# First 16 tiles gathered from x, 16 node blocks finished inside the loop of a two-layer graph network

## What was changed

The indices of groups 0 and 1 are loaded first of all, and GpSimd gathers their 16 tiles from x itself, without waiting for the stored table; VectorE normalizes these gathered rows into the slots. From group 4 on a group's indices are loaded as soon as its slot has been read, ahead of its other loads. The loop is cut in two after group 72, by which all edges into nodes below 2048 have been summed (one more check chooses the path): there 16 blocks are transposed, normalized and split into buffers of their own. After the last group nine blocks are transposed, the products with the first 16 blocks' parts run, the 16 blocks are transposed once more for the last addition, and the products with the other nine follow. The descriptor scratch goes from 8192 to 4096 bytes.

```diff
-HALVES = ((0, 9), (9, BLOCKS))
+EB = 16
+ROOTS = 3
+HALVES = ((0, EB), (EB, BLOCKS))
+SPLIT_ROUNDS = 18
+SPLIT = 4 * SPLIT_ROUNDS
...
+RAW = 2
+RAW_VARIANCE, RAW_STEPS = 6, 12
...
+        raw = [work[:, k * RAW * TG * F:(k + 1) * RAW * TG * F].rearrange("p (t f) -> p t f", f=F) for k in range(3)]
+        raw_stat = work[:, 3 * RAW * TG * F:3 * RAW * TG * F + 4 * RAW * TG].rearrange("p (k t) -> p k t", k=4)
...
+        parts_early = sb("parts_early", [P, EB, PARTS], FP16)
+        h_early = sb("h_early", [P, EB, F], F32)
...
-        sq_1 = nodes(y2[:, :, :].rearrange("p a b -> p (a b)")[:, 0:NF])
-        parts = hot.bitcast(FP16)[:, 0:BLOCKS * PARTS].rearrange("p (b f) -> p b f", f=PARTS)
+        h_parts = (h_early, h_1[:, EB:BLOCKS, :])
+        sq_parts = (nodes(oh_k_half1[:, 0:EB * F]), nodes(y2[:, :, :].rearrange("p a b -> p (a b)")[:, 0:(BLOCKS - EB) * F]))
+        turned_ps = (nodes(mlp_ps[:, 0:EB * F]), nodes(ps[:, 5, 0:(BLOCKS - EB) * F]))
+        again_ps = nodes(ps[:, 6, 0:EB * F])
+        parts = (parts_early, hot.bitcast(FP16)[:, 0:(BLOCKS - EB) * PARTS].rearrange("p (b f) -> p b f", f=PARTS))
...
-        def every_group(eng, step):
+        CENTRED_STEP = 3
+
+        def every_group(eng, step, split=None, step_after=None):

             step(0, 0, 1, True, False)
             rounds = (GROUPS - 2) // 4
-            with eng.Fori(0, rounds) as i:
+            with eng.Fori(0, SPLIT_ROUNDS if split else rounds) as i:
                 for k in range(1, 5):
                     step(4 * i + k, k % 4, i + 1 + k // 4, False, False)
+            if split:
+                split()
+                with eng.Fori(SPLIT_ROUNDS, rounds) as i:
+                    for k in range(1, 5):
+                        (step_after or step)(4 * i + k, k % 4, i + 1 + k // 4, False, False)
             for g in range(4 * rounds + 1, GROUPS):
                 step(g, g % 4, g // 4 + 1, False, g == GROUPS - 1)
...
+            def load_indices(g, slot):
+                sp.dma_start(idx_sb[:, slot, :], src[:, bass.ds(g * TG, TG)]).then_inc(idx_landed[slot], 16)
+
             def load(g, slot, wait):

                 if wait:
+                    sp.wait_ge(scaled_ready, g - 3)
+                    load_indices(g, slot)
                     sp.wait_ge(layer1_ready, g - 3)
-                    sp.wait_ge(scaled_ready, g - 3)
-                    sp.wait_ge(terms_ready, 2 * g - 6)
                 sp.dma_start(rad_sb[:, slot, :], rad[bass.ds(g, 1), :, :].rearrange("a p n -> (a p) n")
                              ).then_inc(rad_landed[slot], 16)
-                sp.dma_start(idx_sb[:, slot, :], src[:, bass.ds(g * TG, TG)]).then_inc(idx_landed[slot], 16)
+                if wait:
+                    sp.wait_ge(terms_ready, 2 * g - 6)
+                elif g >= RAW:
+                    load_indices(g, slot)
                 sp.dma_start(sh_sb[:, slot, :, :], sh[bass.ds(g, 1), :, :].rearrange("a p (t c) -> (a p) t c", c=4)
                              ).then_inc(sh_landed[slot], 16)

+            for g in range(RAW):
+                load_indices(g, g)
...
-            pool.wait_ge(h_stored, 16)
-
-            def gather(slot, use, tiles):
+
+            def gather(slot, use, tiles, first_step):
                 pool.wait_ge(idx_landed[slot], 16 * use)
+                if first_step and slot == RAW:
+                    pool.wait_ge(h_stored, 16)
                 pool.sem_inc(gathers_start, 1)
                 for t in range(tiles):
+                    to, table = h_src[:, slot, t, :], h_table
+                    if first_step and slot < RAW:
+                        to, table = raw[0][:, slot * TG + t, :], x
                     nc.gpsimd.indirect_dma_start(
-                        h_src[:, slot, t, :], None, h_table,
+                        to, None, table,
                         bass.IndirectOffsetOnAxis(ap=idx_sb[:, slot, t:t + 1], axis=0)).then_inc(sources_landed[slot], 16)
...
-            def layer1(g, slot, use, first_of_all=False):
+            def layer1(g, slot, use, first_of_all=False, early_done=False):
                 pe.wait_ge(rad_landed[slot], 16 * use)
+                if early_done:
+                    pe.wait_ge(second_step, CENTRED_STEP)
                 if not first_of_all:
                     pe.wait_ge(silu2_ready, 2 * g)
...
+            def turn_blocks(to, b0, b1):
+
+                for b in range(b0, b1):
+                    m = nc.tensor.transpose(to[:, b - b0, :], agg_t[:, b * P:(b + 1) * P], ident_w[0:F, 0:F])
+                m.then_inc(x1_ready, 1)
+
+            def turn_early():
+                pe.wait_ge(aggregate_added, SPLIT + 1)
+                pe.wait_ge(silu2_ready, 2 * SPLIT + 4)
+                turn_blocks(turned_ps[0], *HALVES[0])
+
+            def step_after(g, slot, use, first_step, last):
+                step(g, slot, use, first_step, last, early_done=True)
...
-            with pe.If(dense(pe)):
-                every_group(pe, step)
-                aggregate(GROUPS - 1, 0)
-                aggregate(GROUPS - 1, 1)
-                turn(GROUPS - 1)
-            with pe.Else():
+            def second_layer(part):
+
+                k0, k1 = HALVES[part]
+                pe.wait_ge(parts_ready, part + 1)
+                for b in (*range(BLOCKS - 2), BLOCKS - 1, BLOCKS - 2):
+                    cols = min(P, N - b * P)
+                    closes = part == 1 and (b % BB == BB - 1 or b == BLOCKS - 2)
+                    for k in range(k0, k1):
+                        m = nc.tensor.matmul(result_ps(b)[0:cols], counts[:, k, b * P:b * P + cols],
+                                             parts[part][:, k - k0, :], start=(b % BB == 0 and k == 0),
+                                             stop=(closes and k == BLOCKS - 1))
+                    if closes:
+                        m.then_inc(sums_ready, 1)
+
...
-            pe.wait_ge(layer0_done, 1)
-            for half, (b0, b1) in enumerate(HALVES):
-                for b in range(b0, b1):
-                    m = nc.tensor.transpose(ps[:, half, (b - b0) * F:(b - b0 + 1) * F], agg_t[:, b * P:(b + 1) * P],
-                                            ident_w[0:F, 0:F])
-                m.then_inc(x1_ready, 1)
...
-                for part, (k0, k1) in enumerate(HALVES):
-                    pe.wait_ge(parts_ready, part + 1)
-                    if part == 0:
-                        pe.wait_ge(x1_copied, 2)
-                    for b in (*range(BLOCKS - 2), BLOCKS - 1, BLOCKS - 2):
-                        cols = min(P, N - b * P)
-                        closes = part == 1 and (b % BB == BB - 1 or b == BLOCKS - 2)
-                        for k in range(k0, k1):
-                            m = nc.tensor.matmul(result_ps(b)[0:cols], counts[:, k, b * P:b * P + cols],
-                                                 parts[:, k, :], start=(b % BB == 0 and k == 0),
-                                                 stop=(closes and k == BLOCKS - 1))
-                        if closes:
-                            m.then_inc(sums_ready, 1)
...
+            with pe.Else():
+                every_group(pe, step, turn_early, step_after)
+                aggregate(GROUPS - 1, 0)
+                aggregate(GROUPS - 1, 1)
+                turn(GROUPS - 1)
+                pe.wait_ge(layer0_done, 1)
+                turn_blocks(turned_ps[1], *HALVES[1])
+                second_layer(0)
+                turn_blocks(again_ps, *HALVES[0])
+                second_layer(1)
...
+            act.wait_ge(raw_step, RAW_VARIANCE)
+            nc.scalar.activation(raw_stat[:, 1, :], raw_stat[:, 3, :], ACT.Sqrt).then_inc(root_ready, 1)
...
-                act.wait_ge(sources_landed[slot], landed(g, use))
-                if not first_step:
+                if first_step:
+                    act.wait_ge(raw_step, RAW_STEPS)
+                else:
+                    act.wait_ge(sources_landed[slot], landed(g, use))
...
+            def root_of(k):
+                b0, b1 = HALVES[k]
+                nc.scalar.activation(checks[:, 10 + k:11 + k], checks[:, 9:10], ACT.Sqrt)
+                act.wait_ge(second_step, k * HALF_STEPS + VARIANCE_STEP - 1)
+                nc.scalar.activation(stat[:, 1, b0:b1], stat[:, 3, b0:b1], ACT.Sqrt).then_inc(root_ready, 1)
+
+            def early_root():
+                root_of(0)
+
+            with act.If(general(act)):
                 every_group(act, only_silu)
                 act.wait_ge(messages_stored, 16 * GROUPS)
-            nc.scalar.activation(checks[:, 9:10], checks[:, 8:9], ACT.Sqrt)
-            for k, (b0, b1) in enumerate(HALVES):
-                act.wait_ge(x1_ready, k + 1)
-                turned = nodes(ps[:, k, 0:(b1 - b0) * F])
-                nc.scalar.copy(x_1[:, b0:b1, 0:MUL], turned[:, :, 0:MUL])
-                nc.scalar.copy(x_1[:, b0:b1, MUL:F].rearrange("p b (w i) -> p b i w", i=3),
```

(158 more changed lines are left out.)

18 lines of the change are left out of this document (6 added, 12 removed).

## The computation

```python
edge_index = jnp.stack([src, dst])
h = jnp.maximum(_layernorm(x, axis=-1), 0.0)
x = x + _L0_gnn_ref(h, edge_index, edge_attr_4, edge_attr_8, 3125, L0_gnn_W1, L0_gnn_b1, L0_gnn_W2, L0_gnn_b2, L0_gnn_W3, L0_gnn_b3,
                    L0_gnn_Ws, L0_gnn_Wv)
h = jnp.maximum(_layernorm(x, axis=-1), 0.0)
x = x + _L1_gnn_ref(h, src, dst)
return x
```

## Where the time went without the edit

| | before |
|---|---|
| time, median of 3 runs | 1101.85 us (1101.73 to 1102.12) |
| time of the profiled execution | 1102.56 us |
| its span | 1100.7 us |
| TensorE matmul (PE) busy | 937.4 us (85%) |
| VectorE (DVE) busy | 926.4 us (84%) |
| ScalarE (ACT) busy | 737.6 us (67%) |
| GpSimd (POOL) busy | 782.1 us (71%) |
| DMA engines, mean busy share in the loop | 0.12 |

### One profiled run, no edit

One profiled execution on the slowest core, in us unless ns is written; L12 is line 12 of the kernel. 1 busy time (PEld: TensorE's weight loads), 2 busy tenths in 40 slices (PEclk: granted clock), 3 DMA queues, 4 the chain that ended last, 5 costly groups with the idle time before them and its releaser, 6 DMA issues.

```text
span 1100.7 us, 26623 instructions
## 1 busy us (share of the span) xinstructions
PE 937.4 (85%) x5791; PEld 409.5 (37%) x5791; DVE 926.4 (84%) x2336; ACT 737.6 (67%) x3059; POOL 782.1 (71%) x813
## 2 busy tenths in 40 slices
PE   5888888888888888888888888888888888888857
PEld 2333333333333333333333333333333333333337
DVE  7788888888888888889888888888888888888865
ACT  4577677667667766766776676677677667767740
POOL 2777777777777777777777777777777777777700
PEclk9999999999999999999999999999999999999989
DMA  4011111111111111111111111111111111111101
GB/s 96 15 20 20 17 19 19 18 18 19 18 17 19 19 18 18 19 19 17 19 18 18 18 18 19 17 18 19 17 18 19 19 17 19 19 17 19 16 3 19
DMA packets 69132, 21.74 MB, mean 20 GB/s; under 512 B 53806, under 2 KB 67104, under 8 KB 69104
## 3 DMA queue, kind: packets, MB, share of 16 engines
q0 software_dynamic: 25792, 13.26, 8.2%
q1 hardware_dynamic: 43312, 8.15, 4.1%
HBM read 20.52 MB, written 0.81 MB: 19 GB/s over the span
## 4 chain that ended last, share of the span: by engine, by line
POOL 67%; issue 25%; PE 3%; DVE 2%; POOLq 1%; DMA 1%; ACT 1%; DVEq 0%; SPq 0%; ACTq 0%
POOL h_src L364 67%; PE ps L549 2%; DMA h_table<-counts 0%; DMA counts<-x 0%; POOLq L362 0%; PE ps L470 0%; DMA h_src<-h_table,idx_sb 0%; POOLq L370 0%; POOLq L361 0%; POOLq L274 0%; POOLq L65 0%; PE ps L447 0%; ACT lhs L628 0%; ACT hot L611 0%; DVE stat L705 0%
## 5 line engine op out<-in xcount | busy, mean ns | idle before, releaser
L364 POOL DMA_INDIRECT h_src<-h_table,idx_sb x806 | 781.3, 969 | 262.8 <-issue 245.3
L470 PE MATMUL ps<-work,hot 128*40 128x344 f32 x1616 | 274.8, 459 | 1.3 <-ACT hot L618 0.4
L841 DVE TENSOR_TENSOR work<-ps,lhs 128x768 f32<-128x768 f32 x202 | 192.4, 952 | 27.9 <-PE ps L470 27.1
L447 PE MATMUL ps<-w_sb,y 64*128 64x256 f32 x1616 | 209.4, 379 | 0.0
L611 ACT ACTIVATE hot<-iota_w,cur 128x40 f32<-128x40 f32 x808 | 200.1, 329 | 0.0
L460 PE MATMUL ps<-hot 128*128 128x300 f16 x808 | 156.0, 295 | 47.1 <-ACT shared L640 46.2
L846 DVE TENSOR_TENSOR work<-ps,lhs 128x768 f32<-128x768 f32 x202 | 191.0, 945 | 0.0
L628 ACT ACTIVATE lhs<-h_src,sh_sb 128x32 f32<-128x32 f32 x808 | 181.9, 307 | 0.0
L582 ACT ACTIVATE y<-ps,b_sb 128x256 f32<-128x256 f32 x202 | 84.8, 471 | 119.8 <-PE ps L403 119.8
L637 ACT CAST counts<-ps 128x275 f32 x404 | 161.2, 399 | 5.5 <-PE ps L460 4.1
L447 PEld LDWEIGHTS ps<-w_sb,y 64*128 64x128 f32 x1616 | 155.1, 190 | 15.6
(11 more groups left out here) (108 smaller groups left out, 734.7 us busy)
## 6 DMA issues: line engine op xcount, KB each, us to landing
h_src<-h_table,idx_sb POOLq DMA_INDIRECT x806
packed<-rad SPq DMA_DIRECT2D x101, 32.0 KB
idx_sb<-src SPq DMA_DIRECT2D x101, 4.0 KB
sh_sb<-sh SPq DMA_DIRECT2D x101, 16.0 KB
counts<-src SPq DMA_DIRECT2D x1, 404.0 KB, 3.4
counts<-dst SPq DMA_DIRECT2D x1, 404.0 KB, 4.0
counts<-first SPq DMA_DIRECT2D x1, 404.0 KB, 5.2
h_table<-counts SPq DMA_DIRECT2D x1, 400.0 KB, 5.2
```

Source lines behind the costliest of these rows:

```text
L364: nc.gpsimd.indirect_dma_start(h_src[:, slot, t, :], None, h_table, bass.IndirectOffsetOnAxis(ap=idx_sb[:, slot, t:t + 1], axis=0)).then_i ...
L447: m = nc.tensor.matmul(tpw_ps[:, half, t * NTP:(t + 1) * NTP], y2[q, slot % 2, edges:edges + P], w3_sb[q, :], start=False, stop=(k == 1))
L470: m = nc.tensor.matmul(agg_ps[t % 2 * UPPER:t % 2 * UPPER + WG, :], oh_w[:, t, :], terms[:, t, 0:MV], start=(t < 2), stop=(t >= TG - 2))
L841: nc.vector.tensor_tensor(terms[:, ts, VEC:ROW].rearrange("p t (k w u) -> p t k w u", k=3, w=MUL), w[:, :, 0:192].rearrange("p t (k w u) - ...
```

## Measured

Faster: a run takes 0.97% less time than it did.

| | before | after |
|---|---|---|
| time, median | 1101.15 us | 1089.47 us |
| ratio after to before | | 0.9903 (95%: 0.9887 to 0.9919) |
| time of the profiled execution | 1102.56 us | 1088.93 us |
| its span | 1100.7 us | 1087.0 us |
| first gather starts | 19.1 us | 3.4 us |

The change is faster by 1%, about half of what was forecast (both columns were timed side by side, so the time of before differs a little from the one above). The last three lines add up to the two spans: the gathers begin 15.7 us earlier and the part behind them is 9.4 us shorter, but the gathers themselves take 11.4 us longer.

A forecast was written before the change was run, and what follows sets the result against it. The prediction took GpSimd's gathers to bound the loop. From 1101.85 us it took 14 for the start, added 1 for the consumers' delay and took 9 for the end: near 1079 us, between 1069 and 1091.

The forecast's parts named there:

- The early start: Start of the kernel: GpSimd's 17.6 us wait shrinks to an index load, moving the chain of gathers up by some 14 us.
- The end: Between last aggregate and layer two's first product: 16 blocks' products start after nine transposes, gaining 7 to 10 us.
- The scratch: Descriptor scratch: halving it should cost nothing, since no wait of GpSimd looks like a full ring.
- The consumers' delay: Start and middle of the loop: later consumers were charged 0 to 3 us at the start and about 0 in the middle.
- the stop in the middle: Finishing 16 blocks stops VectorE and TensorE for 10 to 15 us; GpSimd runs ahead meanwhile, so the charge is about 0.
- The slack: In the loop: ScalarE's waits for gathered rows, about 1.7 us a group, let the consumers give back stalls.
- strongest case against itself: Consumers' loop hardly shorter than the gathers' 10.2 us, delays of 8 and 13 us never caught up: about 1114 us; slower, chance 0.07.
- The delay at the start: Normalizing the 16 tiles delays VectorE's first group by an estimated 8 us, of which 0 to 3 us were charged.

## Afterwards

### Why the prediction was right about the start and the end and wrong in its sum

**The main cause.** The kernel gained 1%, 11.7 us, and not the 23 us forecast, because the change delays the engines that use the gathered rows (the consumers: ScalarE, VectorE and TensorE), these have hardly any slack to catch up with, and the gathers become slower while they lag. VectorE reached its first group 10.4 us later than before (44.4 instead of 34.0 us) and lost some 10 us more in the middle, and with 9.90 us a group of its own against 10.15 for a group of gathers before it won back only 0.25 us a group. ScalarE waited for rows in 23 of the 101 groups; in the others the consumers set the pace, and GpSimd's share of the chain that ended last fell from 67% to 19%.

Meanwhile the gathers took 1037.9 us from the first one's start to the last one's end instead of 1026.5. They lost more time under the two comparisons, fp16 instructions of VectorE with two SBUF operands (0.42 and 0.78 us) under which a gather that has just begun waits for the end: from group 6 on 25.0 us instead of 14.1. But these 11.4 us did not come off the gain in full. Carried on at its own pace (9.90 us a group up to the cut, 9.86 behind it), VectorE would by an estimate have come to the last group at 1042 us instead of 1046, however fast the gathers. So about 4 us go to the slower gathers alone, and about 7 the consumers' own loop would have cost anyway.

With the comparisons replaced by reductions of much the same length with one SBUF operand, the same change was worth 21.7 us (1086.66 to 1065.0 us), close to the forecast. That run does not part the two causes: the hold-ups went, and VectorE's own loop fell from 9.90 to 9.70 us a group as well.

**The early start: right in its time, not in its worth.** The prediction had the chain of gathers begin some 14 us earlier; it began 15.7 us earlier (19.1 to 3.4 us). But the changed kernel with the early start alone taken out took 1096.57 us against 1089.47, so it was worth some 7 us and not the 13 that the sum had for it.

**The end: right.** It forecast 7 to 10 us, since the products with 16 finished blocks need not wait for a normalization; the time behind the last aggregate, where it looked, fell from 36.7 to 28.7 us, 8.0 us. Behind the last gather it is 9.4 us, from 55.1 to 45.7.

**The scratch: right.** Half the descriptor scratch was to cost nothing; put alone into the kernel before, it gave 1101.29 us, ratio 1.0005 (0.9993 to 1.0017).

**The consumers' delay: wrong, and this is the step that failed.** The prediction charged 0 to 3 us for a late first group and 0 for the stop in the middle, because four slots take up a lag and a slack of 1.7 us a group gives it back. The slots did take it up: GpSimd's waits for slots and indices in the loop are 11, none longer than the pause of 0.3 us that stands behind every gather anyway. The slack failed, as the next paragraph shows: it is 0.25 us. And a lag has a price of its own that the prediction did not see. While the consumers wait for each group's rows, VectorE keeps step with the gathers, and a gather that begins under a comparison of the keys loses 0.22 us; while they lag, it loses 0.32, and the comparison of the lanes costs time too. So a group's gathers took 10.26 us from group 6 to 54, where the consumers lagged, and 10.09 from 62 to 74, where they did not. That a lag alone does it was shown on the kernel before, with VectorE's start put off by 19 us and nothing else changed: from group 6 to 27 the gathers lost 9.6 us instead of 3.8, and the kernel took 6.9 us longer, though the lag was gone by group 30 of 101. A part of the 6.9 is a wait of 2.8 us for an index load in that run.

**The slack: read wrong from the profile.** The prediction took ScalarE's wait for gathered rows, 1.7 us a group, as the speed at which the consumers would catch up. It is only that engine's idle time. From group 6 to 54 of the changed kernel, where no consumer waits for rows, a group took 9.90 us (103.0 to 578.0 us over 48 groups), against 10.15 for a group of gathers before: the slack is 0.25 us. So the lag of the start, 31.1 us at group 0, lasted until about group 60, and that of the middle some 20 groups more. The prediction's strongest case against itself, that the consumers' loop is hardly shorter than the gathers' 10.2 us, had the premise right; its 1114 us did not come, as the delays were caught up in the end. The delay at the start was also larger than thought, VectorE being 10.4 us later instead of 8: 3.0 of it are a longer pause after the check that chooses the path, 4.43 us instead of 1.46, where the pause of 3.1 us at the end disappeared. That this comes from the order of the two paths in the program was not tried. The stop in the middle was near the lower end of the 10 to 15 us estimated.

**The hold-up itself.** A gather that begins 0.03 us or more into a comparison of the keys loses what is left of it less 0.13 us: one that began 0.13 us into a comparison of 0.78 took 1.46 us instead of 0.94. The other way round, 161 comparisons of the changed kernel that began while a gather was running took 0.76 to 0.78 us, as always. The Trainium skill's page "SBUF — State Buffer", section "SBUF: two separate sides", says that a VectorE instruction with two SBUF inputs and a GpSimd instruction that reads SBUF take a shared pair of ports by an exclusive lock: the one that starts first has it for its whole instruction, and the other is blocked. The trace agrees for the gather that comes second; it does not show a running gather block the comparison.

**What stays open.** That gathers begin earlier in the comparisons while the consumers lag was counted in the timelines, and that a lag makes them dearer was tried; why keeping step puts them later was not. How the loss is divided between the slower gathers and the consumers' own loop is an estimate, as no run changed the consumers' pace alone.

### What to carry to other kernels

If GpSimd's gathers set the pace, ask of everything that moves VectorE in time, a delay too that the buffers absorb, under which instructions the gathers will then begin; long ones with two SBUF operands cost the gather the rest of their time, less 0.13 us here. The slack of a loop is its own period when nothing holds it back against the period of what does (here 9.90 against 10.15 us), not the idle time of one of its engines. A delay can be given back only by that. And before moving work, see what the stretched issues cost already: in the kernel before they were worth about 16 us (1102.96 to 1086.66 us with one-operand reductions in the comparisons' place).

### What was not expected of the hardware

An fp32 comparison of 600 columns with two SBUF operands holds a gather up exactly as the fp16 one of 1200 does, 1.46 us either way, and both last 0.78 us. A reduction of as many fp32 elements lasts as long and leaves the gather at 0.94. And of the five gathers of the changed kernel that from group 6 on began within 0.03 us of the start of a comparison of the keys none was held up; there the comparison gave way, with 0.81 to 0.84 us.
